# A two-layer gated attention block: the end of the first attention and the first two units of the local layers written in one interleaved order

### Which function is being tuned?

```python
x = x + tanh(g_xattn[0]) * xattn0(layernorm(x), ctx, ctx)      # "first attention", 16 heads of 8
x = x + tanh(g_ffn[0])  * local6(layernorm(x))                 # "local layers"
x = x + tanh(g_xattn[1]) * xattn1(layernorm(x), ctx, ctx)
x = x + tanh(g_ffn[1])  * quantised_ffn(layernorm(x))

def local6(x):
    for i in range(6):
        x = attn_layer(shift_tokens(x), Wqkv[i], q_scale[i], k_scale[i], Wo[i]) + x
        x = ffn_layer(shift_tokens(x), ln_g[i], ln_b[i], W1[i], b1[i], W2[i], b2[i]) + x
    return x

def attn_layer(x, Wqkv, qs, ksc, Wo):                           # 16 heads of 64, window 32
    q, k, v = split(x @ Wqkv)
    q, k = l2norm(q) * qs, l2norm(k) * ksc
    q = q * cos * scale + rotate_half(q) * sin * scale
    k = k * cos / scale + rotate_half(k) * sin / scale
    return local_attention(q, k, v) @ Wo
```

### Which lines change?

The generators of the local layers are now built first and handed to the functions of the first attention, which advance them with `next(onward)` between the stages of its last steps. The loop of the first attention ends at step NB (32) instead of NB + 10, and what the ten extra steps did is written out by hand, with the stages of local units 0 and 1 between. The gate stays, but moves: ACT meets it before its first `copy_v`, DVE before its first `mask_scores`, POOL before `rotate(1, 1)`; until then narrower waits (`queries_made`, `all_scored`, `all_mixed`, `weighed`) stand for it. The tiles of the first attention are laid out in another order, so that what the local units write first falls on tiles that are done. The last stages of the first attention use PSUM banks 0 and 1, the first local ones the pairs 2, 3, 1, 2, 3, 1; after that the pairs rotate as before, but from pair 0 on. ACT starts the local layers with the exp table marked as loaded.

```diff
@@ first attention: tiles @@
-                w_q, w_k, w_v, w_o = (tile(n, [P, D]) for n in ("wq", "wk", "wv", "wo"))
+                layer_norm("0")
+                w_q, w_k, w_v = (tile(n, [P, D]) for n in ("wq", "wk", "wv"))
+                ctx = tile("ctx", [P, NG, GT])
+                keys = [tile(f"keys{i}", [P, 4, GT]) for i in range(2)]
+                queries = [tile(f"queries{i}", [P, GT]) for i in range(2)]
+                values = [tile(f"values{i}", [P, GB, D]) for i in range(2)]
+                expo = [tile(f"expo{i}", [P, H, S]) for i in range(2)]
+                w_o = tile("wo", [P, D])
...
+                layer_norm("f")
@@ banks @@
+            for n, at in enumerate((("variancef", NG - 2), ("mix", NB - 1), ("out", NG - 1), ("meanf", NG - 1), ("variancef", NG - 1))):
+                assert at not in bank_of
+                bank_of[at] = n % 2
@@ PE @@
-                for step in range(FIRST, LAST):
+                for step in range(FIRST, NB):
...
+                last, before = NB - GB, NB - 2 * GB
+                next(onward)
+                variance_f(before)
+                mix(NB - 1)
+                next(onward)
+                project_out(last)
+                next(onward)
+                mean_f(last)
+                next(onward)
+                variance_f(last)
                 phase_end(pe)
@@ ACT @@
+                for step in range(FIRST, NB):
+                    if step == NB - 1:
+                        next(onward)
...
+                next(onward)
+                root_f(before)
+                copy_mix(NB - 1)
+                gate_out(last)
+                next(onward)
+                square_f(last)
+                next(onward)
+                root_f(last)
                 phase_end(act)
@@ DVE @@
+                invert(NB - 1)
+                next(onward)
+                centre_f(NB - GB)
                 phase_end(dve)
@@ POOL @@
+                weigh_values(NB - 1)
+                next(onward)
+                scale_f(before)
+                next(onward)
+                add_out(last)
+                next(onward)
+                scale_f(last)
                 phase_end(pool)
@@ local layers: banks @@
-                        pair_of[stage, u // every] = turn % 4
+                        pair_of[stage, u // every] = (2, 3, 1, 2, 3, 1)[turn] if turn < 6 else (turn - 6) % 4
@@ local layers, PE @@
-                phase_gate(pe, phase)
                 banks = local_banks
+                for i in range(1, 4):
+                    banks.free[i] = first_banks.free[2 * i] + first_banks.free[2 * i + 1]
...
-                for step in range(UNITS + LAST):
+                project(0, 0)
+                project(0, 1)
+                yield
+                project(1, 0)
+                yield
+                project(1, 1)
+                yield
+                transpose_qk(0, 1)
+                transpose_qk(0, 0)
+                yield
+                banks.free[0] = first_banks.free[0] + first_banks.free[1]
+                for step in range(2, UNITS + LAST):
@@ local layers, ACT @@
-                phase_gate(act, phase)
-                act.wait_ge(zeroed, 3)
-                tables_at = {"exp": False}
+                tables_at = {"exp": True}
...
+                    if u < 2:
+                        all_mixed(act)
...
-                for step in range(-1, UNITS + LAST):
+                prepare(0)
+                yield
+                square(0, 0)
+                square(0, 1)
+                yield
+                square(1, 0)
+                reciprocal_norms(0)
+                square(1, 1)
+                yield
+                copy_qk(0, 1)
+                copy_qk(0, 0)
+                yield
+                for step in range(2, UNITS + LAST):
@@ local layers, DVE @@
-                phase_gate(dve, phase)
+                all_scored(dve)
...
-                for step in range(UNITS + LAST):
+                start_layer(0)
+                products(0, 0)
+                products(0, 1)
+                sum_squares(0, 0)
+                sum_squares(0, 1)
+                clamp_norms(0)
+                products(1, 0)
+                yield
+                products(1, 1)
+                sum_squares(1, 0)
+                sum_squares(1, 1)
+                clamp_norms(1)
+                for step in range(2, UNITS + LAST):
@@ local layers, POOL @@
-                phase_gate(pool, phase)
-                for t in (*xs, mlp_xs):
+                queries_made(pool)
+                weighed(pool, NB - 2)
+                for t in xs:
                     pool.memset(t[P // 2:, :, 0:1], 0.0).then_inc(zeroed, 1)
+                pool.wait_ge(zeroed, 2)
+                yield
+                all_scored(pool)
...
-                for step in range(UNITS + LAST):
+                rotate(0, 0)
+                yield
+                rotate(0, 1)
+                yield
+                normalise(0, 1)
+                normalise(0, 0)
+                rotate(1, 0)
+                yield
+                phase_gate(pool, phase)
+                pool.memset(mlp_xs[P // 2:, :, 0:1], 0.0).then_inc(zeroed, 1)
+                pool.wait_ge(zeroed, 3)
+                for step in range(2, UNITS + LAST):
@@ program order, PE (ACT, DVE and POOL alike) @@
-            x0_pe(pe)
             onward = x1_pe(pe)
-            f0_pe(pe, onward)
+            local = f0_pe(pe, onward)
+            x0_pe(pe, local)
+            to_end(local)
             to_end(onward)
```

More of the change, by code:

```diff
@@ L180, in build @@
         head_scales = sb("head_scales", [P, 2, 2, HALF])
+        first_banks = Banks(BANKS)
         def first_attention():
@@ L187, in tile, with layer_norm @@
                     return sb(f"x0_{name}", shape, dt, here)
-                w_q, w_k, w_v, w_o = (tile(n, [P, D]) for n in ("wq", "wk", "wv", "wo"))
+                centred, spread = {}, {}
+                def layer_norm(x):
+                    centred[x] = [tile(f"ln{x}_centred{i}", [P, GT]) for i in range(2)]
+                    spread[x] = [tile(f"ln{x}_spread{i}", [P, GT]) for i in range(2)]
+                layer_norm("0")
[6 more added lines that the diff above has]
+                w_o = tile("wo", [P, D])
                 b_q, b_k = tile("bq", [P, 1]), tile("bk", [P, 1])
@@ L193, in first_attention @@
                 b_o, gated_b_o = tile("bo", [P, 1]), tile("gated_bo", [P, 1])
[L194 to L201, removed]
+                layer_norm("f")
                 vpad = [tile(f"vpad{i}", [P, 4 * VSTEP]) for i in range(3)]
-                expo = [tile(f"expo{i}", [P, H, S]) for i in range(2)]
                 negmax = [tile(f"negmax{i}", [P, H]) for i in range(2)]
@@ L218, in first_attention @@
                 sem("x0_mixed"), sem("x0_mix_copied"), sem("x0_out_made"), sem("x0_gated"), sem("x0_added"))
-            FIRST, LAST = -6, NB + 10
+            FIRST = -6
             MEAN, CENTRE, SQUARE, VARIANCE, ROOT, SCALE = (
@@ L247, in sp, with pe @@
                 sp.dma_start(ctx2[:, rest], dram["ctxT"][:, rest]).then_inc(rest_loaded, 16)
-            def pe(pe):
-                banks = Banks(BANKS)
+            def pe(pe, onward):
+                banks = first_banks
                 pe.wait_ge(mean_ready, 1)
@@ L349, in pe, with act @@
                     mix(step - 1)
+                last, before = NB - GB, NB - 2 * GB
[8 more added lines that the diff above has]
+                variance_f(last)
                 phase_end(pe)
-            def act(act):
+            def act(act, onward):
                 act.preload_act_table_set("natural_log_exp_and_others")
@@ L435, in act, with dve @@
                     gate_out(step - 5)
+                last, before = NB - GB, NB - 2 * GB
+                next(onward)
[6 more added lines that the diff above has]
+                root_f(last)
                 phase_end(act)
-            def dve(dve):
+            def dve(dve, onward):
                 dve.wait_ge(loaded, LOADED)
@@ L514, in dve, with pool @@
                     row_sums(step)
+                invert(NB - 1)
+                next(onward)
+                centre_f(NB - GB)
                 phase_end(dve)
-            def pool(pool):
+            def pool(pool, onward):
                 for i in range(3):
@@ L552, in pool, with queries_made, all_scored, all_mixed @@
                     weigh_values(step - 1)
-                phase_end(pool)
-            return sp, pe, act, dve, pool
-        x0_sp, x0_pe, x0_act, x0_dve, x0_pool = first_attention()
+                last, before = NB - GB, NB - 2 * GB
+                weigh_values(NB - 1)
[3 more added lines that the diff above has]
+                add_out(last)
+                next(onward)
+                scale_f(last)
+                phase_end(pool)
+            def queries_made(engine):
+                engine.wait_ge(q_projected, NG)
+            def all_scored(engine):
+                engine.wait_ge(scored[1], NB)
```

(39 more changed lines are left out.)

### What does the profiler show before the change?

The page is one execution under the profiler, slowest core; times in us unless marked ns, Lnnn a source line. Parts: engine busy times, 40 slices in busy tenths (PEclk is TensorE's granted clock), DMA queues, the critical chain, the costliest instruction groups (busy, mean ns, idle before and its releaser), DMA issues. The chain is left out here.

```text
span 3386.0 us, 130916 instructions
## 1 busy us (share of the span) xinstructions
PE 3245.4 (96%) x56355; PEld 2055.7 (61%) x56386; DVE 2939.8 (87%) x3343; ACT 2381.0 (70%) x4288; POOL 2641.9 (78%) x1408
## 2 busy tenths in 40 slices
PE   7977999999999999999999999999999999988996
PEld 4544666666666666666666666666666666654554
DVE  6868999999999989899999999899999898955887
ACT  6865576767777677777676767676776777757895
POOL 1228988888888888888888888888888888853576
PEclk9988999999999999999999999999999999999998
DMA  2001433343433443334434333433344333340000
GB/s 95 2 1 52 125 109 113 117 123 119 120 114 114 123 125 115 114 113 123 127 114 120 111 112 120 123 117 114 114 125 126 111 115 113 114 142 4 2 11 17
DMA packets 229190, 336.06 MB, mean 99 GB/s; under 512 B 39047, under 2 KB 151045, under 8 KB 228229
## 3 DMA queue, kind: packets, MB, share of 16 engines
q1 hardware_dynamic: 228612, 327.68, 31.8%
HBM read 124.14 MB, written 102.76 MB: 67 GB/s over the span
## 5 line engine op out<-in xcount | busy, mean ns | idle before, releaser
L747 PE MATMUL psum<-w_qkv,f_xs 128*128 128x512 f32 x2304 | 1081.5, 605 | 12.2 <-DVE f_times_sin L1081 7.6
L1222 POOL TENSOR_TENSOR f_rotated<-f_times_cos,f_times_sin 128x1024 f32<-128x1024 f32 x384 | 909.0, 2368 | 8.8 <-DVE f_times_sin L1081 8.8
L1230 POOL TENSOR_TENSOR f_rotated<-f_rotated,f_rnorm 128x1024 f32<-128x1024 f32 x384 | 723.5, 1905 | 30.2 <-ACT f_rnorm L941 3.3
L747 PEld LDWEIGHTS psum<-w_qkv,f_xs 128*128 128x128 f32 x2304 | 410.2, 191 | 397.6 <-issue 378.0
L930 ACT ACTIVATE f_squares<-psum 128x1024 f32<-128x1024 f32 x384 | 393.4, 1025 | 343.0 <-PE psum L747 339.4
L1214 POOL TENSOR_TENSOR f_probs<-f_probs,f_rowsum 128x1024 f32<-128x1024 f32 x192 | 365.7, 1905 | 324.8 <-DVE f_rowsum L1120 324.8
L1080 DVE TENSOR_TENSOR f_times_cos<-psum,rot 128x1024 f32<-128x1024 f32 x384 | 470.1, 1224 | 124.7 <-ACT f_squares L930 120.3
L948 ACT COPY f_qkT<-psum 128x1024 f32<-128x1024 f32 x384 | 369.8, 1013 | 210.4 <-PE psum L757 210.4
L1081 DVE TENSOR_TENSOR f_times_sin<-psum,rot 128x1024 f32<-128x1024 f32 x384 | 466.4, 1214 | 0.0
L1088 DVE TENSOR_REDUCE f_sumsq<-f_squares 128x16 f32<-128x1024 f32 x384 | 463.8, 1210 | 0.0
L757 PEld LDWEIGHTS psum<-consts,f_rotated 128*128 128x128 f32 x3072 | 348.7, 141 | 96.2 <-issue 88.7
(11 more groups left out here) (175 smaller groups left out, 5166.8 us busy)
## 6 DMA issues: line engine op xcount, KB each, us to landing
f_v_moved<-f_v SPq DMA_DIRECT2D x768, 128.0 KB, 2.8
turned_blocks<-w_qkv SPq DMA_DIRECT2D x192, 512.0 KB, 3.0
f_probsT<-turned_blocks SPq DMA_DIRECT2D x768, 128.0 KB, 2.8
w_qkv<-in_l_wqkv SPq DMA_DIRECT2D x18, 512.0 KB, 4.1
w_o<-in_l_wo SPq DMA_DIRECT2D x6, 512.0 KB, 4.4
w_qkv<-in_ctxT SPq DMA_DIRECT2D x1, 2048.0 KB, 8.8
out<-x_f_result SPq DMA_DIRECT2D x8, 256.0 KB, 2.2
w<-in_l_w SPq DMA_DIRECT2D x6, 341.0 KB
```

The lines of the kernel that those rows point to most:

```text
L747: mm = pe.matmul(pairs[i][:, j * BANK:(j + 1) * BANK], xs[g % 2][:, u % GB, :], w_qkv[:, part * INNER + j * BANK:part * INNER + (j + 1) * ...
L1222: pool.tensor_tensor(rotated[u % 2][:, part].rearrange("p h (s d) -> p s h d", s=2), halves(times_cos[part][:, :]), halves(times_sin[part] ...
L1230: pool.tensor_tensor(rt, rt, rnorm[u % 2][:, part * H:(part + 1) * H].unsqueeze(2).broadcast_to([P, H, HD]), ALU.mult).then_inc(normalised ...
```

### How long did it take before?

| | |
|---|---|
| time, median of 3 runs | 3382.57 us (3381.92 to 3393.36) |
| the profiled execution's own time | 3387.84 us |
| its span in the profile | 3386.0 us |
| mean granted TensorE clock | 0.982 of full speed |

### What happened to the run time?

The edit hardly moved the run time (-0.45%).

| | before | after |
|---|---|---|
| time, median | 3387.43 us (9 runs, 3381.92 to 3393.36) | 3372.91 us (9 runs, 3359.74 to 3376.20) |
| ratio to before | | 0.9955, 95% interval 0.9942 to 0.9969 |
| the profiled execution's span | 3386.0 us | 3373.5 us |
| its mean granted TensorE clock | 0.982 | 0.985 |

The kernel became 0.45% faster, 15.2 us by the ratio, against 14 forecast. The same kernel run again beside two experiments gave 0.9941 (0.9928 to 0.9954), so whether the gain is over or under half a per cent stays undecided. The forecast time of 3368.5 us was counted from 3382.57 us, the median of the first three runs of the kernel before; over nine runs that median is 3387.43 us.

The account below looks back on a forecast made before the run. Latency was taken to bound the kernel about the gate; running both chains at once would cut 34.8 us to 21 us, saving about 14 us. That gave 3368.5 us, 0.4% faster, range 3362 to 3374.

Parts of the forecast that it names:

- a saving of about 14 us: From the first attention's last reciprocal to POOL's rotation in unit 1: 34.8 us before, 21 us after, about 14 us saved.
- The sum over POOL's list: At the boundary: POOL's three rotations 7.0 us, two normalisations 3.8, two scales and one add 3.8, together 14.6 us.
- the clock only as a risk: At the boundary, within the rival: PE's clock would stay at its lower level for longer.
- The gain should pass whole to the end: After the boundary: later units follow at the pace of full engines, so the about 14 us saved reach the kernel's end.
- The rival of the forecast: Attention's tail waits behind local work, PE's clock stays low longer, shifted pairs collide: loses the 14 us and 10 more, 3392 us.
- the shifted PSUM pairs would collide: At the end of the local layers, part of the rival's loss of the 14 us and 10 more; no separate size.

### Why was the prediction right in size, and what it left out?

The prediction was a saving of about 14 us, 3368.5 us in a range of 3362 to 3374, and the kernel ran 15.2 us faster by the ratio at 3372.9 us. Running it again gave 20 us (ratio 0.9941). That the time fell into the range owes something to luck: the forecast was counted from 3382.6 us, the median of three runs, and nine runs put the kernel before at 3387.4 us, so the same saving of 14 us ends near 3373, 1 us inside the upper bound. And 19 runs of the kernel before, unchanged, spread over 14.8 us.

**The main cause is the overlap of two chains, each of which left the engines idle.** With the advances of the local generators taken out of the changed kernel, and its new layout, banks, narrower waits and saved table load kept, 3383.3 us were measured, ratio 0.9989 (0.9977 to 1.0001), against 0.9941 for the changed kernel on the same chip. POOL's rotation of unit 1's k, the first local work behind the new gate, then started 36.6 us after the attention's last reciprocal, against 20.4 us interleaved. In the kernel before it was 35.1 us. The medians on that chip, 3383.3 and 3369.7 us, differ by 13.6 us. Filling the old kernel's waits with matmuls that nobody reads raised the clock of the stretch from 0.71 to 0.97 and shortened it by only 2.6 us, so most of the 13 to 15 us won there is overlap and not clock.

**The sum over POOL's list held.** It put 21 us from the end of the reciprocal to that rotation: 3.3 us until DVE has the first products, 14.6 us of POOL work of both chains, 3 us of waiting for the attention's last root. The trace had 21.9 us in the first profile and 20.2 us in the second: 4.2 and 3.3 us to the first rotation, 14.6 and 14.7 us of work, 2.9 and 2.1 us of waiting for the root. Counting the work of the engine that serves both chains, and adding only the waits that the other chain can't fill, was enough.

**The sum had no term for the clock.** The forecast took the stretch at the boundary as the whole gain, and thought of the clock only as a risk. In fact the clock rose. In the 170 us from 220 us on, PE had 44 us at half rate before (mean clock 0.87), 37 us with the interleaving taken out (0.89), 24 us with idle matmuls in the kernel before (0.93), 20 us in both profiles of the changed kernel (0.94). Over whole runs, times follow the mean clock: 19 runs of the kernel before had mean clocks from 0.981 to 0.987.

| mean clock of the run | before | before, with idle matmuls | changed, no interleaving | changed |
|---|---|---|---|---|
| 0.981 | 3393.1, 3393.1, 3393.5 | | 3393.5 | |
| 0.983 | 3387.1 to 3388.4 (5 runs) | | 3384.3, 3389.2 | |
| 0.985 | 3381.6, 3381.7 | 3384.0 | 3385.2 | 3372.9 to 3376.2 (4 runs) |
| 0.987 | 3378.7, 3380.9 | 3379.3, 3382.0 | 3377.2, 3377.3, 3379.1 | 3369.9, 3371.8, 3372.2 |

Down the column of before, 0.001 of clock goes with (3393.3 - 3379.8) / 6 = 2.2 us. Along the line of 0.987, the interleaved kernel is 3379.8 - 3371.3 = 8.5 us faster than before, and neither idle matmuls nor the change without interleaving is faster by more than about 2 us. The median clock of before was 0.983 and that of the changed kernel's first nine runs 0.986, which would make another 3 x 2.2 = 6.6 us, and 8.5 + 6.6 = 15.1 us. But that sum does not show that 6.6 us are the clock's. It prices half clock the same everywhere, and the traces do not:

| trace | start to the last reciprocal | at half clock | from there to `turn_probs` of unit 10 | at half clock |
|---|---|---|---|---|
| before | 236.2 | 24 | 206.7 | 33 |
| before, with idle matmuls | 229.7 | 9 | 203.6 | 12 |
| changed, no interleaving | 228.0 | 0 | 206.8 | 37 |
| changed | 239.3 | 33 | 189.7 | 11 |
| changed, again | 228.1 | 0 | 192.8 | 19 |

(`turn_probs` is DVE's transposition of the probabilities, once per unit; half clock is worked out from the mean clock of the window, which is rounded, so it is good to 1 or 2 us.) Up to the last reciprocal the two traces of the changed kernel, of the same code, differ by 33 us of half clock and 11 us of time, a third. At the boundary, where PE mostly waits, the idle matmuls took away 21 us of half clock and 3.1 us of time, or 3.7 us with the 0.6 us by which they held up the gate, about a sixth. So half clock at the boundary costs less than elsewhere, and a comparison at equal mean clock makes the interleaving look worth less than it is: by these traces the 8.5 us are a lower estimate. Marked out in the traces, the interleaved kernel wins 13.9 to 17.1 us between the reciprocal and unit 10, of which by the idle matmuls some 3 to 4 us can be had by clock alone. That is an estimate from one or two traces of each kernel.

The Trainium skill says on the page "TensorE: Matmul & The Clock Gate", under "What's actually happening", that "the default state is throttled, and activity releases the throttle". The run with idle matmuls agrees: between the last reciprocal and the rotation of unit 1's k PE was busy for 25.6 of 32.5 us instead of 19.8 of 35.1 us, and the clock of that stretch was 0.97 instead of 0.71.

What stays open is how much of the higher mean clock of whole runs the interleaving earns and how much is chance. Without interleaving the median clock was 0.9855 in 12 runs, also above the 0.983 of before, with a time that isn't clearly better than before's. The idle matmuls gave the kernel before a median clock of 0.987 and 9.5 us (ratio 0.9972, 0.9960 to 0.9984), more than the 3 us that its trace shows at the boundary; where the rest arises is not shown.

**"The gain should pass whole to the end" missed by 2 us.** Between `turn_probs` of units 10 and 191 the changed code took 2592.9 us and the code before 2590.4 us. Of this 1.84 us are lost in one step, between units 26 and 27, in both traces of the changed kernel and in the one with the interleaving taken out, and in neither trace of the old code. So the loss comes with the rest of the change, and not with the interleaving. DVE's rows there, in the changed kernel:

```profile
667.82 0.25 DVE L1217 RECIPROCAL f_rowsum<-f_rowsum 128x16 f32<-128x16 f32 x1
668.25 1.83 DVE L1191 TENSOR_SCALAR f_sumsq<-f_sumsq 128x32 f32<-128x32 f32 x1 [0.18 <-issue]
```

POOL's row in the changed kernel at that time:

```profile
668.15 1.90 POOL L1327 TENSOR_TENSOR f_probs<-f_probs,f_rowsum 128x1024 f32<-128x1024 f32 x1 [1.44 <-DVE f_rowsum L1217]
```

The same place in the kernel before:

```profile
681.82 0.12 DVE L1096 TENSOR_SCALAR f_sumsq<-f_sumsq 128x32 f32<-128x32 f32 x1
681.98 1.90 POOL L1214 TENSOR_TENSOR f_probs<-f_probs,f_rowsum 128x1024 f32<-128x1024 f32 x1 [1.45 <-DVE f_rowsum L1120]
682.19 1.22 DVE L1111 TENSOR_REDUCE f_negmax<-f_probs 128x16 f32<-128x1024 f32 x1 [0.26 <-issue]
```

The clamp of 32 numbers per row, `clamp_norms`, takes 0.12 us where it starts ahead of POOL's multiplication, and 1.83 us where it stands behind, after an issue gap of 0.2 us: it then ends at 670.08, when POOL ends (670.05). Why the issue gap moved by one instruction was not tried, and that the loss of the step is this wait is read from the rows alone.

**The rival of the forecast**, that the tail of the attention would be held up by local work and the clock stay low longer, came true in its first half only: the attention's last scale started 20.5 us after the last reciprocal instead of 12.2 us. What that cost is POOL's 2.9 us of waiting ahead of the scale, which the sum had in it; the first units don't read its result. The clock went the other way. The forecast also feared that the shifted PSUM pairs would collide at the end of the local layers. That is not seen: from `turn_probs` of unit 191 to the end it took 351.6 us, and 353.6 us in the second trace, against 352.7 us before.

### What carries over to other kernels?

Where one phase drains in a chain over all engines and the next fills in another, write them in one order and size the gain on the engine that serves both: its work in both chains, plus the waits that neither can fill. Then look at the granted clock, because runs of one kernel can differ by it as much as two kernels do. Its mean over the run is not enough: put marks in both traces and see in which stretch the half clock lies, since here it cost a third of its length in the first attention (11 us for 33) and about a sixth at the boundary, where PE waited (3.7 us for 21). A cheap probe of a stretch is to fill the waits of the old kernel with matmuls that nobody reads, and to measure the stretch and not only the total.

### What did the runs show of the hardware that was not expected?

- Times of one kernel follow its mean clock: 19 runs of the kernel before spread over 14.8 us (3378.7 to 3393.5), and those with a clock of 0.987 are 13.4 us faster than those with 0.981. That spread is as large as the change.
- A tiny DVE operation between SBUF tiles can take ten times its time beside a POOL instruction. The clamp's median is 0.12 us, its longest 2.08 us in the changed kernel. At the boundary it took 1.46 us (248.20 to 249.66) and ended as POOL's rotation did (249.62), and that lies on the path to the norms of unit 0. The Trainium skill, page "SBUF — State Buffer", section "SBUF: two separate sides", describes a port pair that DVE and GpSimd share as an exclusive lock, held for the whole instruction, where the DVE instruction runs in a 2-port mode or has two inputs in SBUF. The ends in the traces, 0.04 us apart, agree with such a lock; no row shows in which mode the clamp ran, and no run here moved the clamp to test it alone.
